# Second attention: exponentials and maxima a unit further ahead, output copy behind the exponential, output sum leading on VectorE

## The chip, the cores and the metric

The kernel runs on one core of a Trainium2 chip. TensorE (PE, with its weight loads as PEld), VectorE (DVE), ScalarE (ACT), GpSimd (POOL) and SyncE (SP) each run an instruction stream of their own, in order, and meet at semaphores. Times are device microseconds of one execution; the metric is the median of the runs. A hardware profile of one execution gives the timeline that is read here.

## The reference

Four gated residual steps on x (2 x 512 x 256) with a context (2 x 1024 x 192): a perceiver-like cross attention, a feed-forward with signed binary weights, a second cross attention, and a mixture of 16 experts. The change is in the second attention alone:

```python
q = hidden_states @ Wq          # 16 heads of 64; hidden_states: layernorm(x), 512 rows
k = encoder_hidden_states @ Wk  # 1024 context rows
v = encoder_hidden_states @ Wv
scores = jnp.einsum('bhsd,bhkd->bhsk', q, k) * scale
probs = jax.nn.softmax(scores, axis=-1)
out = jnp.einsum('bhsk,bhkd->bhsd', probs, v)
out = out.transpose(0, 2, 1, 3).reshape(B, S, H * Dh)
out = out @ Wo + bo             # then x = x + tanh(g_xattn[1]) * out
```

## The kernel before, in words

Every product is computed in parts: a float32 value is split into a high and a low half of a rounded type, and the cross products of the halves are summed in PSUM.

The second attention (`L1`, layer 1) runs over four groups of four heads and two batches: eight calls of `attention`, called rounds here. `heads(g_, more)` does the two rounds of a group. The first three groups run in a hardware loop on every engine (`Fori(0, NG1 - 1)`, waits against register values there), the last group is written out behind it (waits on constants). A round has 16 units u; a unit is one head of the group and 128 rows of queries against 1024 keys. `C` numbers the rounds for the semaphores.

The work of a unit, engine by engine:

- *scores* (TensorE, line 588, recorded as L270): four matmuls of 512 columns into a score buffer of two PSUM banks (banks 0 and 1 for even u, 3 and 4 for odd). It waits for the exponential of unit u - 2 (`expd`), which frees the buffer.
- *maximum* (VectorE, L1280): the negated row maximum of the scores, into one of two slots of `nmax`.
- *exponential* (ScalarE, L1000): exp of the scores plus that maximum into one of two halves of `probs`, with the row sum. It waits for the maximum (`maxed`) and for the turn of unit u - 2 (`turned`).
- *turn* (TensorE, L610): eight transposes of the probabilities, four into bank 6 (g_ = 0) and four into bank 2 (g_ = 1). It waits for the exponential of its own unit and for the low halves of unit u - 1 (`p_lo`), which free the banks.
- *copies* (ScalarE, L1024): two, the high halves of the turned probabilities (`p_hi`).
- *halves* (VectorE, L1291): two, the low halves (`p_lo`).
- *values* (TensorE, L621): each pair k of units is multiplied with the values in sixteen matmuls into bank 7, eight (half 0) in the even iteration and eight (half 1) in the odd one, two iterations behind the turns. Half 0 waits for the halves of unit 2k + 1 and, as bank 7 must be free, for the output sum of pair k - 1 (`o_sum`).
- *output copy* (ScalarE, L1011) and *output sum* (VectorE, L1299), once a pair: two halves of bank 7 are added. The copy waits for half 1 of the values (`pv_done`), the sum for the copy (`o_tmp`).

Before, one iteration u issues in this order:

```
TensorE: turn u; scores u+2; (from u = 15: next round's projections); values of pair u//2 - 1
ScalarE: [even u >= 4: output copy of pair u//2 - 2]; copies of u; exponential u+1; (u = 16, 17: projections)
VectorE: maximum u+1; [even u >= 4: output sum]; halves of u; (u = 16: row sums); (u = 16, 17: projections)
```

At the end of a round (all but the last) the projections of the next round are mixed in: `project` on TensorE (L270), `project_hi` on ScalarE (L1141, L1144, L1149), `project_lo` on VectorE (L1503, L1507): fourteen jobs, of which jobs 0 and 1 (queries, twelve matmuls together) and jobs 2 and 3 (keys, ten) are issued by the *filler* in iterations u = 15 and u = 16. Jobs 4 and 5 follow the last values of the round. Then come the row sums turned by TensorE (`out_rows`, L669), the normalisation (`out_norm`, L1332, which stands in VectorE's queue behind the wait for the copies of jobs 4 and 5), jobs 6 to 13, and the output projection with its halves.

SyncE issues the loads (weights of the next group, once the old ones are split by GpSimd); GpSimd splits weights, copies queries (L424) and makes the low halves of some keys (L408), and the next round's scores wait for these.

Of the kernel before, what the change touches and what calls it, by code (L numbers as in the profile page):

```python
# [34 lines left out]
UNITS = 16  # L35
# [55 lines left out]
def program(nc, stack, x_d, ctx_d, ctxT_d, mask_d, cst_d, bo_d, gbias_d, w0_d, k0_d, k1_d, k2_d, w1_d,  # L91
# [146 lines left out]
    s = {n: sem(n) for n in names}  # L238
# [330 lines left out]
    def _(pe):  # L569
# [26 lines left out]
        def attention(L, b, C, filler=None):  # L596

            U0, K0 = UNITS * C, BLOCKS * C
            G0 = L.ng * UNITS * C if L.layer == 0 else 32 * C + 32

            def turn(u, g_):
                G = G0 + L.ng * u + g_
                if g_ == 0:
                    pe.wait_ge(s["expd"], U0 + u + 1)
                if L.layer == 1 or g_ == 0:
                    first(pe, "p_lo", G - L.ng + 1)
                out = L.turn(u, g_)
                for i in range(4):
                    c = (4 * g_ + i) * P
                    last = nc.tensor.transpose(out[:, i * P:i * P + P], L.probs[:, u % 2, c:c + P], eye_ap)  # L610
                last.then_inc(s["turned"], 1)

            def values(k, half):
                hd = 2 * (k // 4) + k % 2
                if half == 0:
                    pe.wait_ge(s["p_lo"], G0 + L.ng * (2 * k + 2))
                    first(pe, "o_sum", K0 + k)
                n = L.kt // 2
                for kt in range(half * n, half * n + n):
                    for j in range(2):  # L620
                        last = mm(PS[:, 7, 0:256], L.v[:, kt, hd, :], L.pt[j][:, k % 2, kt, :],  # L621
                                  start=(kt == 0 and j == 0), stop=(kt == L.kt - 1 and j == 1))
                if half == 1:
                    last.then_inc(s["pv_done"], 1)

            if L.layer == 0:
                pe.wait_ge(s["q_twice"], HG * C + HG)
                pe.wait_ge(s["qk0_lo"], 8 * b + 5)
                pe.wait_ge(s["qk0_lo_pool"], 8 * b + 5)
                pe.wait_ge(s["qk0_scaled"], 8 * b + 8)  # L630
                pe.wait_ge(s["qlo_zeroed"], 2 * b + 2)
                for u in (0, 1):
                    if u == 1:
                        pe.wait_ge(s["v0_lo"], 12 * b + 12)
                    for n in range(L.nb):
                        scores(L, C, u, n)
            first(pe, "x_att", 2 * C - 1)
            for u in range(UNITS + 2):
                if u < UNITS:
                    for g_ in range(L.ng):  # L640
                        turn(u, g_)
                if L.layer == 0 and u + 2 == UNITS // 2:
                    pe.wait_ge(s["qk0_lo"], 8 * b + 8)
                    pe.wait_ge(s["qk0_lo_pool"], 8 * b + 8)
                if L.layer == 1 and u + 2 == UNITS // 2:
                    pe.wait_ge(s["k_lo"], 4 * (C - 1))
                if u + 2 < UNITS:
                    scores(L, C, u + 2, 0)
                    if L.layer == 1:
                        scores(L, C, u + 2, 1)  # L650
                elif filler:
                    filler(u)
                if u == 2:
                    first(pe, "x_att", 2 * C)
                    if L.layer == 1:
                        pe.wait_ge(s["ln_lo"], 4 * NB + 4)
                if u >= 2:
                    values(u // 2 - 1, u % 2)
                if u + 2 < UNITS and L.layer == 0:
                    scores(L, C, u + 2, 1)  # L660
                    scores(L, C, u + 2, 2)
# [187 lines left out]
        def heads(g_, more):  # L849

            for b in range(NB):
                C = 2 * g_ + b + 2
                nxt = b == 0 or more
                J1 = 28 * g_ + 14 * (b + 1)

                def next_projections(u):

                    if u < UNITS - 1 or u > UNITS:
                        return
                    if u == UNITS - 1 and b == 1:  # L860
                        pe.wait_ge(s["w1q_split"], g_ + 2)
                    pe.wait_ge(s["expd"], UNITS * C + u)
                    project(1 - b, J1, range(2) if u == UNITS - 1 else range(2, 4))

                attention(L1, b, C, next_projections if nxt else None)
                if nxt:
                    project(1 - b, J1, range(4, 6))
                else:
                    pe.wait_ge(s["expd"], UNITS * C + UNITS)
                    ln_turn(4 * NB + 1, LN_BANKS[0], late0)  # L870
                out_rows(C)
                if nxt:
                    project(1 - b, J1, range(6, 8))
                    first_scores(C + 1, J1, 0)
                    pe.wait_ge(s["at_norm"], 2 * C + 2)
                    project(1 - b, J1, range(8, 14))
                else:
                    pe.wait_ge(s["gw_split"], 1)
                    router(0)
                if b == 0:  # L880
                    pe.wait_ge(s["w1o_split"], g_ + 1)
                out_project(L1, b, C)
                if nxt:
                    first_scores(C + 1, J1, 1)
# [93 lines left out]
    def _(act):  # L978
# [24 lines left out]
        def attention(L, b, C, filler=None):  # L1003
            U0, K0 = UNITS * C, BLOCKS * C
            G0 = L.ng * UNITS * C if L.layer == 0 else 32 * C + 32

            def out_copy(k):
                h = k % 2
                act.wait_ge(s["pv_done"], K0 + k + 1)
                first(act, "o_sum", K0 + k - 1)  # L1010
                a_(L.tmp[DH * h:DH * h + DH, k % 2, :], PS[0:DH, 7, 0:256], ACT.Copy).then_inc(s["o_tmp"], 1)  # L1011

            if L.layer == 0:
                exp(L, C, 0)
            for u in range(UNITS + 3):
                if u >= 4 and u % 2 == 0:
                    out_copy(u // 2 - 2)
                if u < UNITS:
                    for g_ in range(L.ng):
                        G = G0 + L.ng * u + g_  # L1020
                        act.wait_ge(s["turned"], G + 1)
                        if g_ == 0:
                            first(act, "pv_done", K0 + u // 2 - 1)
                        a_(L.pt[0][:, (u // 2) % 2, 4 * g_:4 * g_ + 4, (u % 2) * P:(u % 2) * P + P],  # L1024
                           L.turn(u, g_).rearrange("p (t n) -> p t n", t=4), ACT.Copy).then_inc(s["p_hi"], 1)
                if u + 1 < UNITS:
                    exp(L, C, u + 1)
                if filler:
                    filler(u)
# [122 lines left out]
        def heads(g_, more):  # L1152
            for b in range(NB):
                C = 2 * g_ + b + 2
                nxt = b == 0 or more
                J1 = 28 * g_ + 14 * (b + 1)

                def next_projections(u):
                    project_hi(C + 1, J1, {UNITS: range(2), UNITS + 1: range(2, 4)}.get(u, ()))

                def next_norm(u):
                    if u == 2:
                        ln_root(4 * NB + 1)

                attention(L1, b, C, next_projections if nxt else next_norm)
                if nxt:
                    project_hi(C + 1, J1, range(4, 10))
                    exp(L1, C + 1, 0)
                else:
                    ln_split(3 * NB + 1, 0, LNH)  # L1170
                out_hi(L1, b, C)
                if nxt:
                    project_hi(C + 1, J1, range(10, 14))
# [32 lines left out]
    def _(dve):  # L1206
# [75 lines left out]
        def attention(L, b, C, filler=None):  # L1282
# [28 lines left out]
                        last = v.tensor_copy(dst, src.unsqueeze(3).to_broadcast([P, 2, 2, DH]))  # L1311
                    inc(last, "rspread")

            if L.layer == 0:
                maximum(L, C, 0)
            for u in range(UNITS + 3):
                if u + 1 < UNITS:
                    maximum(L, C, u + 1)
                if u >= 4 and u % 2 == 0:
                    out_sum(u // 2 - 2)  # L1320
                if u < UNITS:
                    split(u)
                if u == UNITS:
                    spread_sums()
                if filler:
                    filler(u)
# [187 lines left out]
        def heads(g_, more):  # L1514
            for b in range(NB):
                C = 2 * g_ + b + 2
                nxt = b == 0 or more
                J1 = 28 * g_ + 14 * (b + 1)

                def next_projections(u):  # L1520
                    project_lo(J1, {UNITS: range(2), UNITS + 1: range(2, 4)}.get(u, ()))

                def next_norm(u):

# [227 lines left out]
```

## Time and profile before

| | |
|---|---|
| three runs | 1255.44, 1260.61, 1258.67 us; median 1258.67 |
| the profiled execution | 1258.23 us; its span 1256.4 us |
| mean granted TensorE clock | 0.964 of 2.4 GHz |
| instructions | 20142 |
| the rounds of the second attention | first turns at 447, 520, 591, 664, 735, 806, 875 and 944 us; the last ends near 997 us |

The span is from the first to the last instruction that the profiler saw; the execution has a little around it (1.8 us). Times of the timeline count from the span's start. PE durations in it are modelled to their end and overlap their followers, so starts say more than ends. What stands in brackets behind a row is the idle time of that engine before it, and what ended it.

### The profile page before, as it was taken

Reading aid. Unit: us, or ns where it says so; the run is one execution under the profiler, and the core shown is the slowest. Engines: PE = TensorE matmul, PEld = TensorE weight load, DVE = VectorE, ACT = ScalarE, POOL = GpSimd, SP = SyncE. Lnnn points to the kernel's source line nnn. Section 1 sums busy time; section 2 is a strip of 40 time slices with the busy share of each in tenths; the row PEclk is TensorE's granted clock in tenths of the full one; section 3 lists DMA queues with packets and bytes.
Section 4 is the critical chain, followed back from the end, with each engine's and each line's share of the span. In section 5 each row is a group of like instructions: output and inputs, shape, how many; then the busy total and the mean of one; then the engine's idle time right before and its main releaser. Section 6 shows DMA issues by size and latency. Waiting matters only on the chain. (4 is left out here: it accounts for less than half of the span.)

```text
span 1256.4 us, 20142 instructions
## 1 busy us (share of the span) xinstructions
PE 1096.7 (87%) x6824; PEld 954.4 (76%) x6824; DVE 898.7 (72%) x1517; ACT 680.0 (54%) x1237; POOL 279.0 (22%) x280
## 2 busy tenths in 40 slices
PE   1869986996599789898989989899998988999998
PEld 1758876886488568787878878788887876888887
DVE  6689848998733677786878777887878755555555
ACT  3567755773211467675766767676867622222222
POOL 5050005003511310303030110403020023344432
PEclk9889998999799989999999999999999979999999
DMA  4000000003101000001000010000000003344332
GB/s 149 1 5 1 1 1 1 1 1 111 28 16 39 1 1 1 2 1 37 2 1 1 2 36 2 1 1 14 14 1 1 1 26 100 99 117 117 106 100 78
DMA packets 18045, 38.18 MB, mean 30 GB/s; under 512 B 3776, under 2 KB 10048, under 8 KB 17440
## 3 DMA queue, kind: packets, MB, share of 16 engines
q1 hardware_dynamic: 17952, 37.01, 10.1%
q8 instruction: 50, 0.82, 0.3%
q14 instruction: 43, 0.35, 0.1%
HBM read 35.76 MB, written 1.25 MB: 29 GB/s over the span
## 5 line engine op out<-in xcount | busy, mean ns | idle before, releaser
L270 PE MATMUL PS<-R 128*128 128x512 f32 (+2 forms) x2728 | 642.4, 380 | 60.1 <-DVE R L1337 14.2
L270 PEld LDWEIGHTS PS<-R 128*128 128x128 f32 x2728 | 461.2, 198 | 137.7 <-issue 32.8
L1291 DVE TENSOR_TENSOR R<-PS,R 128x512 fp32r<-128x512 f32 x352 | 225.4, 685 | 62.7 <-ACT R L1024 57.4
L1024 ACT ACTIVATE R<-PS 128x512 fp32r<-128x512 f32 x352 | 190.0, 596 | 147.2 <-PE PS L610 147.2
L610 PE MATMUL PS<-eye,FA 128*128 128x128 f32 x1408 | 189.2, 280 | 41.0 <-ACT FA L1000 31.6
L610 PEld LDWEIGHTS PS<-eye,FA 128*128 128x128 f32 x1408 | 155.5, 142 | 75.1 <-issue 26.0
L621 PEld LDWEIGHTS PS<-R 128*128 128x128 f32 x1408 | 186.1, 189 | 26.5 <-issue 11.8
L621 PE MATMUL PS<-R 128*128 128x256 f32 x1408 | 193.4, 283 | 8.7 <-DVE FB L1299 8.4
L1000 ACT ACTIVATE FA<-PS,nmax 128x1024 f32<-128x1024 f32 (+1 forms) x160 | 193.1, 1207 | 3.8 <-DVE nmax L1280 3.7
L1280 DVE TENSOR_REDUCE nmax<-PS 128x1 f32<-128x1024 f32 x128 | 155.4, 1214 | 5.8 <-issue 4.7
L424 POOL TENSOR_SCALAR R<-R 64x512 fp32r<-64x512 f32 x40 | 26.1, 654 | 437.9 <-ACT R L1141 378.0
L936 PEld LDWEIGHTS PS<-R 128*128 128x128 f32 x624 | 83.2, 195 | 11.7 <-DVE R L1586 5.5
L936 PE MATMUL PS<-R 128*128 128x256 f32 x624 | 85.5, 288 | 6.6 <-DVE R L1586 6.6
L1188 ACT ACTIVATE FA<-PS 128x512 f32<-128x512 f32 x52 | 31.1, 599 | 100.5 <-PE PS L270 100.5
L1581 DVE TENSOR_TENSOR FA<-FA 128x512 f32<-128x512 f32 x52 | 40.6, 780 | 49.8 <-ACT FA L1188 49.6
L1586 DVE TENSOR_TENSOR R<-FA,R 128x512 fp32r<-128x512 f32 x52 | 47.2, 908 | 37.0 <-ACT R L1191 36.9
L1191 ACT ACTIVATE R<-FA 128x512 fp32r<-128x512 f32 x52 | 32.9, 632 | 62.8 <-DVE FA L1581 42.1
L1470 DVE CAST R<-FA 128x512 fp32r<-128x512 f32 x32 | 21.0, 657 | 52.9 <-ACT FA L1131 52.9
L1299 DVE TENSOR_TENSOR FB<-PS,FA 64x256 f32<-64x256 f32 x80 | 34.2, 427 | 24.9 <-ACT FA L1011 22.7
L1011 ACT ACTIVATE FA<-PS 64x256 f32<-64x256 f32 x80 | 30.2, 377 | 35.0 <-PE PS L621 28.8
L1270 DVE CUSTOM_DVE_ANT_0 PS<-PS,FB 128x1024 f32<-128x1024 f32 x32 | 39.4, 1231 | 9.8 <-PE PS L270 9.7
L1131 ACT ACTIVATE FA<-PS,tg 128x512 f32<-128x512 f32 x16 | 11.0, 687 | 64.9 <-PE PS L270 64.9
(159 smaller groups left out, 1037.0 us busy)
## 6 DMA issues: line engine op xcount, KB each, us to landing
FB<-comb SPq DMA_DIRECT2D x48, 256.0 KB, 3.8
wst<-we_in SPq DMA_DIRECT2D x26, 384.0 KB, 4.0
wst<-w_in SPq DMA_DIRECT2D x4, 1024.0 KB, 5.7
wst<-w_in SPq DMA_DIRECT2D x3, 512.0 KB, 6.5
x<-x_in SPq DMA_DIRECT2D x2, 512.0 KB, 5.7
FB<-ctxT_in SPq DMA_DIRECT2D x2, 512.0 KB, 4.1
FB<-k_in SPq DMA_DIRECT2D x8, 128.0 KB, 2.5
FB<-ctxT_in SPq DMA_DIRECT2D x4, 256.0 KB, 4.0
```

The source lines that it names most:

```text
L270: last = mm(out, a, b, start=(n == 0), stop=(n == len(passes) - 1), skip_group_check=skip)
L610: last = nc.tensor.transpose(out[:, i * P:i * P + P], L.probs[:, u % 2, c:c + P], eye_ap)
L621: last = mm(PS[:, 7, 0:256], L.v[:, kt, hd, :], L.pt[j][:, k % 2, kt, :], start=(kt == 0 and j == 0), stop=(kt == L.kt - 1 and j == 1))
L936: last = mm(PS[:, 4 + T // 2, (T % 2) * D:(T % 2) * D + D], a, w, start=False, stop=False, skip_group_check=True)
L1000: a_(L.probs[:, u % 2, :], L.score[u % 2], ACT.Exp, bias=nmax[:, u % 2:u % 2 + 1], scale=1.0, accum_out=sums[:, u:u + 1]).then_inc(s["expd ...
L1024: a_(L.pt[0][:, (u // 2) % 2, 4 * g_:4 * g_ + 4, (u % 2) * P:(u % 2) * P + P], L.turn(u, g_).rearrange("p (t n) -> p t n", t=4), ACT.Copy) ...
L1270: step(v.tensor_tensor_reduce(L.score[r][:, 0:NCTX], L.score[r][:, 0:NCTX], maskbias, 1.0, -BIG, ALU.add, ALU.max, accum_out=nmax[:, 2 + r ...
L1280: inc(v.tensor_reduce(nmax[:, r:r + 1], L.score[r], AX.X, ALU.max, negate=True), "maxed")
L1291: inc(v.tensor_tensor(lo, turned, hi.bitcast(F32), ALU.subtract), "p_lo")
L1299: inc(v.tensor_tensor(at32[rows, p, qh * 256:qh * 256 + 256], PS[DH:P, 7, 0:256], L.tmp[rows, k % 2, :], ALU.add), "o_sum")
L1581: inc(v.tensor_tensor(hful[:, h, :], hcomb[:, h, :], silu[:, h, :], ALU.mult), "e_full")
L1586: inc(v.tensor_tensor(eh[:, h, 1, :], hful[:, h, :], eh[:, h, 0, :].bitcast(F32), ALU.subtract), "e_lo")
```

## The change

It touches the second attention's order of issue on three engines, and which iteration issues four projection jobs. No operation is added, removed or resized, no buffer moves, and no wait is dropped.

- TensorE: scores u+2 are issued ahead of turn u instead of behind it (with the wait for `k_lo` that belongs to unit 8).
- ScalarE: exponential u+1 leads the iteration; the output copy and the copies of u stand behind it.
- VectorE: maximum u+2 instead of u+1 in iteration u (maximum 1 ahead of the loop), and the output sum leads the iteration.
- The projections of the next round: jobs 0 and 1 in iteration 14 on TensorE and 15 on the other two engines, jobs 2 and 3 in 15 and 16; one iteration earlier on each.

The new order of an iteration:

```
TensorE: scores u+2; turn u; (u = 14, 15: projections); values of pair u//2 - 1
ScalarE: exponential u+1; [output copy]; copies of u; (u = 15, 16: projections)
VectorE: [output sum]; maximum u+2; halves of u; (u = 16: row sums); (u = 15, 16: projections)
```

```diff
--- before.py
+++ after.py
@@ -636,18 +636,20 @@
                         scores(L, C, u, n)
             first(pe, "x_att", 2 * C - 1)
             for u in range(UNITS + 2):
+                if L.layer == 1 and u + 2 == UNITS // 2:
+                    pe.wait_ge(s["k_lo"], 4 * (C - 1))
+                if L.layer == 1 and u + 2 < UNITS:
+                    scores(L, C, u + 2, 0)
+                    scores(L, C, u + 2, 1)
                 if u < UNITS:
                     for g_ in range(L.ng):
                         turn(u, g_)
                 if L.layer == 0 and u + 2 == UNITS // 2:
                     pe.wait_ge(s["qk0_lo"], 8 * b + 8)
                     pe.wait_ge(s["qk0_lo_pool"], 8 * b + 8)
-                if L.layer == 1 and u + 2 == UNITS // 2:
-                    pe.wait_ge(s["k_lo"], 4 * (C - 1))
                 if u + 2 < UNITS:
-                    scores(L, C, u + 2, 0)
-                    if L.layer == 1:
-                        scores(L, C, u + 2, 1)
+                    if L.layer == 0:
+                        scores(L, C, u + 2, 0)
                 elif filler:
                     filler(u)
                 if u == 2:
@@ -855,12 +857,12 @@
 
                 def next_projections(u):
 
-                    if u < UNITS - 1 or u > UNITS:
+                    if u < UNITS - 2 or u > UNITS - 1:
                         return
-                    if u == UNITS - 1 and b == 1:
+                    if u == UNITS - 2 and b == 1:
                         pe.wait_ge(s["w1q_split"], g_ + 2)
-                    pe.wait_ge(s["expd"], UNITS * C + u)
-                    project(1 - b, J1, range(2) if u == UNITS - 1 else range(2, 4))
+                    pe.wait_ge(s["expd"], UNITS * C + u + 1)
+                    project(1 - b, J1, range(2) if u == UNITS - 2 else range(2, 4))
 
                 attention(L1, b, C, next_projections if nxt else None)
                 if nxt:
@@ -1013,6 +1015,8 @@
             if L.layer == 0:
                 exp(L, C, 0)
             for u in range(UNITS + 3):
+                if L.layer == 1 and u + 1 < UNITS:
+                    exp(L, C, u + 1)
                 if u >= 4 and u % 2 == 0:
                     out_copy(u // 2 - 2)
                 if u < UNITS:
@@ -1023,7 +1027,7 @@
                             first(act, "pv_done", K0 + u // 2 - 1)
                         a_(L.pt[0][:, (u // 2) % 2, 4 * g_:4 * g_ + 4, (u % 2) * P:(u % 2) * P + P],
                            L.turn(u, g_).rearrange("p (t n) -> p t n", t=4), ACT.Copy).then_inc(s["p_hi"], 1)
-                if u + 1 < UNITS:
+                if L.layer == 0 and u + 1 < UNITS:
                     exp(L, C, u + 1)
                 if filler:
                     filler(u)
@@ -1156,7 +1160,7 @@
                 J1 = 28 * g_ + 14 * (b + 1)
 
                 def next_projections(u):
-                    project_hi(C + 1, J1, {UNITS: range(2), UNITS + 1: range(2, 4)}.get(u, ()))
+                    project_hi(C + 1, J1, {UNITS - 1: range(2), UNITS: range(2, 4)}.get(u, ()))
 
                 def next_norm(u):
                     if u == 2:
@@ -1311,12 +1315,14 @@
                         last = v.tensor_copy(dst, src.unsqueeze(3).to_broadcast([P, 2, 2, DH]))
                     inc(last, "rspread")
 
-            if L.layer == 0:
-                maximum(L, C, 0)
+            ahead = 1 + L.layer
+            maximum(L, C, L.layer)
             for u in range(UNITS + 3):
-                if u + 1 < UNITS:
-                    maximum(L, C, u + 1)
-                if u >= 4 and u % 2 == 0:
+                if L.layer == 1 and u >= 4 and u % 2 == 0:
+                    out_sum(u // 2 - 2)
+                if u + ahead < UNITS:
+                    maximum(L, C, u + ahead)
+                if L.layer == 0 and u >= 4 and u % 2 == 0:
                     out_sum(u // 2 - 2)
                 if u < UNITS:
                     split(u)
@@ -1518,7 +1524,7 @@
                 J1 = 28 * g_ + 14 * (b + 1)
 
                 def next_projections(u):
-                    project_lo(J1, {UNITS: range(2), UNITS + 1: range(2, 4)}.get(u, ()))
+                    project_lo(J1, {UNITS - 1: range(2), UNITS: range(2, 4)}.get(u, ()))
 
                 def next_norm(u):
```

## Rows read from the trace of the kernel before

**Rows 1.** The page's first part: busy time, share of the span, instructions.

```profile
PE 1096.7 (87%) x6824; PEld 954.4 (76%) x6824; DVE 898.7 (72%) x1517; ACT 680.0 (54%) x1237; POOL 279.0 (22%) x280
```

**Rows 2.** Timeline (start, duration, engine, line, idle before), one unit of a loop round.

```profile
672.79 0.86 PEld L610 LDWEIGHTS PS<-eye,FA 128*128 128x128 f32 x8 [0.24 <-issue]
672.79 1.09 PE L610 MATMUL PS<-eye,FA 128*128 128x128 f32 x8
673.48 1.09 ACT L1024 ACTIVATE R<-PS 128x512 fp32r<-128x512 f32 x2 [0.81 <-PE PS L610]
674.45 1.12 ACT L1000 ACTIVATE FA<-PS,nmax 128x1024 f32<-128x1024 f32 x1
675.45 0.21 ACT L1000 ACTIVATION_READ_ACCUMULATOR FA<-PS,nmax 128x1 f32 x1
675.79 1.09 PE L610 MATMUL PS<-eye,FA 128*128 128x128 f32 x8
```

**Rows 3.** Timeline, weight loads of two turns in a round of the last group.

```profile
884.02 0.85 PEld L610 LDWEIGHTS PS<-eye,FA 128*128 128x128 f32 x8 [0.16 <-ACT FA L1000]
886.94 0.85 PEld L610 LDWEIGHTS PS<-eye,FA 128*128 128x128 f32 x8 [0.16 <-ACT FA L1000]
```

**Rows 4.** Timeline, hand-offs between VectorE and ScalarE, a loop round, then the last.

```profile
592.11 1.23 DVE L1280 TENSOR_REDUCE nmax<-PS 128x1 f32<-128x1024 f32 x1 [2.38 <-issue]
593.45 1.11 ACT L1000 ACTIVATE FA<-PS,nmax 128x1024 f32<-128x1024 f32 x1 [0.57 <-DVE nmax L1280]
594.45 1.21 DVE L1280 TENSOR_REDUCE nmax<-PS 128x1 f32<-128x1024 f32 x1
...
957.42 1.11 ACT L1000 ACTIVATE FA<-PS,nmax 128x1024 f32<-128x1024 f32 x1
958.53 0.36 ACT L1011 ACTIVATE FA<-PS 64x256 f32<-64x256 f32 x1
958.92 0.43 DVE L1299 TENSOR_TENSOR FB<-PS,FA 64x256 f32<-64x256 f32 x1 [0.85 <-ACT FA L1011]
```

**Rows 5.** Timeline, the opening of a loop round, to its seventh unit.

```profile
663.77 1.03 PE L610 MATMUL PS<-eye,FA 128*128 128x128 f32 x8
663.97 1.23 DVE L1280 TENSOR_REDUCE nmax<-PS 128x1 f32<-128x1024 f32 x1 [0.17 <-PE PS L270]
...
666.79 1.09 PE L610 MATMUL PS<-eye,FA 128*128 128x128 f32 x8 [1.06 <-ACT FA L1000]
...
681.79 1.09 PE L610 MATMUL PS<-eye,FA 128*128 128x128 f32 x8
```

**Rows 6.** Timeline, the end of the same round, from turn 14 on.

```profile
705.77 1.09 PE L610 MATMUL PS<-eye,FA 128*128 128x128 f32 x8
...
708.77 1.09 PE L610 MATMUL PS<-eye,FA 128*128 128x128 f32 x8 [0.53 <-ACT FA L1000]
709.61 3.01 PE L270 MATMUL PS<-R 128*128 128x512 f32 x12
713.41 2.46 PE L270 MATMUL PS<-R 128*128 128x512 f32 x10
713.61 0.38 ACT L1011 ACTIVATE FA<-PS 64x256 f32<-64x256 f32 x1 [3.07 <-PE PS L621]
713.89 2.41 ACT L1141 ACTIVATE R<-PS 64x512 fp32r<-64x512 f32 x4
715.57 2.81 DVE L1503 SCALAR_TENSOR_TENSOR R<-PS,R 64x512 fp32r<-64x512 f32 x4
715.71 2.08 PE L621 MATMUL PS<-R 128*128 128x256 f32 x16
...
722.94 1.29 DVE L1332 TENSOR_TENSOR FB<-PS,FB 128x512 f32<-128x512 f32 x2 [1.25 <-ACT R L1146]
```

**Rows 7.** Windows of 5 us: busy (x instructions) by engine, granted clock, DMA.

```profile
515.00:520.00 5.00, 4.93 (x27) 4.87 (x28) 2.43 (x6) 0.00 (x0) 4.06 (x3) 0.69 0.01 3
...
800.00:805.00 5.00, 2.98 (x25) 3.01 (x26) 3.96 (x7) 0.90 (x4) 4.92 (x2) 1.00 0.01 3
```

## The prediction

> **What bounds the kernel now.** I read the page first: TensorE is busy for 87% of the span and VectorE for 72% [rows 1]. That is an average over stages with different limits, so it doesn't settle what the second attention waits for. I call one call of that attention a round (eight of them, 16 units each). From the timeline I took one unit from the middle of a round [rows 2]. The next turn starts 3.00 us after this one, and the reader can follow one ring through the rows: turn at 672.79, ScalarE's two copies from 673.48 (0.69 later, when the first four transposes are done), the exponential of the next unit at 674.45 (0.97 later), its sum read out at 675.66, the next turn at 675.79 (0.13 later). 0.69 + 0.97 + 1.21 + 0.13 = 3.00, so the ring has no slack. The exponential waits in ScalarE's queue behind the copies of the turn before it, and the next turn waits for the exponential. The first six rounds run in a hardware loop. In the last group the same ring takes 2.92 [rows 3], 0.08 less.
>
> Is TensorE full? The weight loads stand still 0.24 us ahead of each turn [rows 2] and 0.16 in the last group [rows 3]. 3.00 − 0.24 and 2.92 − 0.16 both give 2.76 us as what TensorE needs for a unit. The Trainium skill ("Trainium Kernel Development and Optimization", Performance Expectations) says that matmul busy time is a bad measure of nearness to the limit, as matmuls are pipelined, and that weight-load busy time is a good one. By the page's rule the floor is the 2.76 of the weight loads; by matmul busy time it would be about 2.92 and the sum below would shrink to the first rival.
>
> **The steady unit after.** TensorE now does scores u+2, turn u, values; ScalarE exponential u+1, output copy, copies of u; VectorE output sum, maximum u+2, the two halves of u. The exponential needed by turn u+1 is asked for before turn u's copies, so the ring above is gone. What replaces it? I looked for rings that close in the new order. The tightest runs over two units: output sum, maximum, two halves, maximum, exponential (it waits for that maximum), output copy (now queued behind the exponential), next output sum. From the rows of hand-offs [rows 4]: the sum 0.43 (958.92); maximum to next maximum with both halves between 2.34 (592.11 to 594.45); the maximum 1.23 and 0.11 until the exponential begins (593.45); exponential to output copy 1.11 (957.42 to 958.53); copy 0.36; 0.03 to the sum. That is 5.61 for two units, 2.81 for one, just above TensorE's 2.76. So a loop unit goes from 3.00 to 2.81. In the last group hand-offs are some 0.08 shorter, so there I take 0.13 as the gain of a unit. Bounds: 2.76 (TensorE) below; above, 3.00, if each of the six hand-offs of the new ring costs the 0.13 of [rows 2] and the matmuls that release the copy come late. I take the ring's 2.81, as its terms are all rows of adjacent instructions.
>
> I count units 6 to 13 of every round here: 6 × 8 × 0.19 = 9.1 and 2 × 8 × 0.13 = 2.1, together 11.2 us.
>
> **The opening of a round.** Before, turn 0 to turn 6 takes 18.0 us [rows 5], or 17.8 with the gap of 0.24 taken off. In the new order, laid out by hand from the durations above with scores 2 at 0: maximum 1 ends at 1.4 (it starts 0.20 after, rows 663.77 and 663.97 of that group), exponential 1 runs 1.5 to 2.7, scores 3 starts at 2.8. ScalarE copies unit 0 only behind that exponential, so VectorE's halves of unit 0 run 3.3 to 4.6, turn 1 starts at 4.0 (its second half at 4.6), turn 2 at 6.3 (second half at 6.9). TensorE idles at these places much as it did before turn 1 (1.06, [rows 5]). From unit 3 on it is nearly gapless: turn 3 at 9.3, turn 4 at 12.0, values behind the first output sum at 12.9, turn 5 at 14.8, unit 6 at 16.7. The gain is 1.1 a round, 8.8 for eight. Bounds: 0, if VectorE's late halves cost all that the early scores win, and 2.0, the two gaps of about 1 us.
>
> **The end of a round.** Here the edit costs. Seven rounds project for the next one. The first two projections move to unit 14, the next two to unit 15. Put turn 14 at 0 [rows 6]. TensorE: turn 0.84 (708.77 to 709.61), twelve matmuls and the eight of values 3.80 (709.61 to 713.41), so turn 15 starts at 4.64; ten matmuls 2.30 (713.41 to 715.71) and 0.95 of values, so it is ready for values 7 at 8.7. But values 7 needs output sum 6. VectorE has four halves of the moved projections queued ahead of that sum, and ScalarE has their copies queued behind the copies of unit 15 and ahead of output copy 6. Copies of unit 15 start at 4.64 + 0.69, the projection's at 6.3; the first job is out after half of 2.41, at 7.5; VectorE's four take 2.81, to 10.3; the sum 0.43, to 10.8. So TensorE waits 2.1 us, and values 7 starts at 10.8 where it started at 9.9 before (715.71). Turn 14 itself, with no scores to cover it, waits up to 0.3 for the halves of unit 13. The next projections, whose copies lead to the normalisation at 722.94 [rows 6], start that much later; part of it is won back, as ScalarE now stands idle where it was working without a break. I take a loss of 1.0 a round, 7.0 for seven; bounds 0 (all won back) and 2.1 (the whole wait stays).
>
> **At no cost.** The wait for the key halves of GpSimd ahead of scores 8 moves ahead of turn 6, and that for the split weights from unit 15 to unit 14; both are met long before, as GpSimd is done with them in the first units of a round. If they weren't, TensorE would stand with its whole queue. No DMA moves, and no instruction of SP's or GpSimd's queue. GpSimd's copies of the queries are released about 1 us earlier, beside work that doesn't use them. The last round has no projections; its norm on VectorE and the two table loads cost the same in either order, give or take 1 us.
>
> **The sum.** 11.2 + 8.8 − 7.0 = 13.0 us. The profiled execution took 1258.2 us (0.4 under the median of 1258.7), so 1245.2.
>
> **The rivals.**
> - *TensorE is full already.* Its matmuls are busy for nearly the whole unit, and in the last group a unit takes 2.92. If that is the floor, loop units gain 0.08 (48 × 0.08 = 3.8), the last group nothing, and the openings 0.6 each (4.8); less 7.0 for the ends: 1256.6. Against it stands the gap in the weight loads [rows 2, 3].
> - *A new ring as long as the old one.* The output copy behind the exponential, the sum ahead of the maximum: if that ring takes 3.00 a unit, only openings and ends are left, 1258.2 − 8.8 + 7.0 = 1256.4. For it: it needs only 0.07 more at each of its six hand-offs. Against: rows show 0.03 to 0.13.
> - *The end gives its wait back.* If the projections' earlier start pays for the stall, the sum is 20.0: 1238.2. Against it: ScalarE's last copies still wait for a projection that TensorE can't start before values 7.
> - *Slower: the clock at the end of a round.* TensorE's 2.1 us of idleness before values 7 could lower its clock. At 515 to 520 the granted clock is 0.69, a mean of its two levels (1.2 and 2.4 GHz), right behind a wait of 2.4 us; at 800 to 805, behind a like wait, it is 1.00 [rows 7]. So it happens behind some waits of this size. What follows the stall is 2.08 of values and 2.30 of projections; at half clock they take up to 4.4 us more. It decides where an end costs more than 2.9 us (the 1.0 and 13.0 / 7): with the whole 4.4 in each of seven rounds, the time is 1245.2 + 30.8 = 1276. [...]
>
> **How the numbers follow.** Forecast 0.55, TensorE full 0.15, the new ring 0.12, the end given back 0.10, slower 0.08. 0.5% (6.3 us) is about what a measurement of this kernel can tell from no change. The forecast with bounds (2.76 to 2.87 a unit, ends 0.5 to 1.5) spans 1239 to 1251 and is faster; so is the end given back. The two rivals near 1256.5 are within 0.5%. Faster 0.65, same 0.27, slower 0.08. The range reaches from the end given back to the two middle rivals, 1237 to 1257, and leaves out the slower case and tails.
>
> **What would show it.** Right: turns 2.8 us apart in loop rounds, exponential u+1 starting before the copies of u, output sum directly behind output copy; in each of seven rounds a TensorE wait of about 2 us ahead of values 7, put down to VectorE's output sum. Wrong: turns still 2.92 to 3.00 apart, with TensorE waiting for the output sum or for the halves of VectorE in each unit; or windows behind the new stall with a granted clock well under 1.

## The result and the profile after

The changed kernel takes 1253.18 us (median of six runs, 1246.27 to 1256.10), the kernel before 1259.13 beside it: a ratio of 0.9955, interval 0.9936 to 0.9975. In a second set it was 1253.62 against 1257.01, 0.9988 (0.9966 to 1.001). So it is faster by 3 to 6 us, about what can be told from no change; the second interval includes 1. I had forecast 13.0.

The profiled execution of the changed kernel took 1246.27, the fastest of its six, with a granted clock of 0.970 where the others had 0.960 to 0.966. Its distance of 12 us to the profile of before is therefore no measure of the change, and I compare the stage itself: from the first instruction of TensorE behind the first exponential (turn 0 before, scores 2 in the new order) to the transposes of L575 behind the last round. Two rows of the kernel before, then the same two places of the changed one:

```profile
446.99 1.09 PE L610 MATMUL PS<-eye,FA 128*128 128x128 f32 x8 [0.63 <-ACT FA L1000]
996.55 1.04 PE L575 MATMUL PS<-eye,FA 128*128 128x128 f32 x8
```

```profile
443.22 1.20 PE L270 MATMUL PS<-R 128*128 128x512 f32 x4 [0.72 <-ACT FA L1002]
989.32 1.03 PE L575 MATMUL PS<-eye,FA 128*128 128x128 f32 x8
```

That is 549.6 us before and 546.1 after. A profile from the second set shows 447.06 to 993.19, again 546.1. The stage gains 3.5 us. (From turn 0 to the same end it would be 545.1 and a gain of 4.5, but scores 2 now stand ahead of turn 0, and their 1.0 us has to be counted.)

The page's first part, beside [rows 1], shows next to nothing: the same instruction counts, TensorE at 88% of the span and VectorE at 72%, the busy times within 1%.

Two units of a loop round and a part of the next two, the timeline of the changed kernel (start, duration, engine, line, idle before); it answers to [rows 2, 4]:

```profile
672.92 1.09 PE L270 MATMUL PS<-R 128*128 128x512 f32 x4
673.88 0.38 ACT L1013 ACTIVATE FA<-PS 64x256 f32<-64x256 f32 x1
674.29 0.43 DVE L1303 TENSOR_TENSOR FB<-PS,FA 64x256 f32<-64x256 f32 x1 [0.55 <-ACT FA L1013]
674.75 1.23 DVE L1284 TENSOR_REDUCE nmax<-PS 128x1 f32<-128x1024 f32 x1
676.00 1.29 DVE L1295 TENSOR_TENSOR R<-PS,R 128x512 fp32r<-128x512 f32 x2
...
676.75 0.42 PEld L610 LDWEIGHTS PS<-eye,FA 128*128 128x128 f32 x4 [0.26 <-DVE R L1295]
677.21 1.21 DVE L1284 TENSOR_REDUCE nmax<-PS 128x1 f32<-128x1024 f32 x1
677.34 0.42 PEld L610 LDWEIGHTS PS<-eye,FA 128*128 128x128 f32 x4 [0.18 <-DVE R L1295]
677.44 1.20 ACT L1028 ACTIVATE R<-PS 128x512 fp32r<-128x512 f32 x2 [0.23 <-PE PS L610]
...
678.53 1.11 ACT L1002 ACTIVATE FA<-PS,nmax 128x1024 f32<-128x1024 f32 x1
679.62 0.37 ACT L1013 ACTIVATE FA<-PS 64x256 f32<-64x256 f32 x1
680.03 0.43 DVE L1303 TENSOR_TENSOR FB<-PS,FA 64x256 f32<-64x256 f32 x1 [0.41 <-ACT FA L1013]
680.48 1.22 DVE L1284 TENSOR_REDUCE nmax<-PS 128x1 f32<-128x1024 f32 x1
...
682.82 1.21 DVE L1284 TENSOR_REDUCE nmax<-PS 128x1 f32<-128x1024 f32 x1
...
684.14 1.11 ACT L1002 ACTIVATE FA<-PS,nmax 128x1024 f32<-128x1024 f32 x1
685.37 0.38 ACT L1013 ACTIVATE FA<-PS 64x256 f32<-64x256 f32 x1
685.78 0.43 DVE L1303 TENSOR_TENSOR FB<-PS,FA 64x256 f32<-64x256 f32 x1 [0.55 <-ACT FA L1013]
```

The old ring is gone and a new one of two units stands in its place, through the links that I had named: output sum 674.29, maximum, halves, maximum, exponential 678.53, output copy 679.62, output sum 680.03. It takes 5.74 us, where I had 5.61, and the next one 5.75 (680.03 to 685.78). TensorE waits for it in every second unit (the 0.26 and 0.18 of the weight loads, for VectorE's halves). From scores 8 (672.92) to scores 15 (693.04) are 20.12 / 7 = 2.87 us a unit.

The opening and the end of the same round; they answer to [rows 5, 6]:

```profile
656.95 1.03 PE L610 MATMUL PS<-eye,FA 128*128 128x128 f32 x8
...
673.85 1.03 PE L610 MATMUL PS<-eye,FA 128*128 128x128 f32 x8
...
702.59 2.41 ACT L1145 ACTIVATE R<-PS 64x512 fp32r<-64x512 f32 x4
703.81 2.81 DVE L1509 SCALAR_TENSOR_TENSOR R<-PS,R 64x512 fp32r<-64x512 f32 x4 [0.28 <-ACT R L1145]
705.29 0.38 ACT L1013 ACTIVATE FA<-PS 64x256 f32<-64x256 f32 x1 [0.29 <-PE PS L621]
706.65 0.42 DVE L1303 TENSOR_TENSOR FB<-PS,FA 64x256 f32<-64x256 f32 x1
707.13 2.77 PE L621 MATMUL PS<-R 128*128 128x256 f32 x16 [1.87 <-DVE FB L1303]
709.70 3.46 PE L270 MATMUL PS<-R 128*128 128x512 f32 x10
```

Turn 0 to turn 6 takes 16.90 us (18.02 before). At the end values 7 waits 1.87 us for the output sum, which stands behind four halves of the moved projections; such a wait of 1.86 to 1.97 stands at the same place in all seven rounds that project.

In this round the stall was followed by something else: sixteen matmuls of values took 2.77 and the projections 3.46 (2.18 and 2.46 behind the same stall in another round). The windows of the changed kernel right behind two of its stalls, and the one with the wait ahead of the output projection (columns as in [rows 7], the granted clock third from the right):

```profile
705.00:710.00 5.00, 3.13 (x20) 2.92 (x19) 4.84 (x11) 2.70 (x6) 2.49 (x4) 0.84 0.01 2
710.00:715.00 5.00, 5.00 (x28) 4.31 (x28) 1.82 (x4) 3.22 (x7) 1.07 (x1) 0.82 0.00 0
780.00:785.00 5.00, 5.00 (x24) 4.51 (x22) 4.02 (x8) 1.30 (x4) 0.49 (x1) 0.66 0.00 0
795.00:800.00 5.00, 4.28 (x25) 4.31 (x26) 2.66 (x6) 0.00 (x0) 4.65 (x4) 0.72 0.00 0
```

So the clock fell to its lower level for a while; I call that a dip. One dip costs some 1.5 us (from values 7 at 707.13 to the first matmuls of jobs 6 to 13 at 714.69 are 7.56 us, 6.01 in a round without a dip). The profile of before has two dips between its rounds, the two of the changed kernel three each. Three of these six stand right behind the new stall, which was there fourteen times. One more dip stands in the opening of the first round in both profiles of the changed kernel (granted clock 0.76 and 0.79 at 450 to 455), and not in that of before (1.00).

The stage piece by piece, from the starts of turns and scores in the timelines of both:

| piece | before | after | gain | forecast |
|---|---|---|---|---|
| openings, turn 0 to 6, eight | 149.6 | 141.5 | 8.1 | 8.8 |
| unit in a loop round (48 counted) | 3.00 | 2.87 | 6.0 | 9.1 |
| unit in the last group (16) | 2.93 | 2.89, 2.88 | 0.7 | 2.1 |
| ends, from the eighth of these units to the next turn 0: five | 28.74 | 29.90 | −5.8 | with the next: −7.0 |
| the two ends in the last group | 27.40 | 28.62 | −2.4 | |
| tail of the last round | | | 0.4 | 0 |
| dips of the clock between rounds | 2.6 | 4.8 | −2.2 | 0 |
| scores 2 ahead of the first turn 0 | 0 | 1.0 | −1.0 | 0 |
| sum | | | 3.8 | 13.0 |

Ends are those without a dip; turn 14 has no scores ahead of it any more and starts 0.67 before the eighth unit is over, which is taken off. As the pieces run from turn to turn, the scores that now lead the very first turn are a piece of their own. The dip in the first opening is counted in the openings. The sum of 3.8 stands against 3.5 measured.

### The profile page after: what moved, and what is told of

Read it like the earlier page. It is cut to its first block and busy times, and to the rows that moved or that the text cites. A ratio compares the mean times of both kernels' runs of the same rounds, so it can differ in the third digit from the quotient of the medians.

```text
span 1244.5 us, 20138 instructions
## 1 busy us (share of the span) xinstructions
PE 1091.2 (88%) x6824; PEld 945.1 (76%) x6824; DVE 899.6 (72%) x1517; ACT 683.1 (55%) x1237; POOL 277.8 (22%) x280
## 3 DMA queue, kind: packets, MB, share of 16 engines
HBM read 35.76 MB, written 1.25 MB: 30 GB/s over the span
## 5 line engine op out<-in xcount | busy, mean ns | idle before, releaser
L270 PE MATMUL PS<-R 128*128 128x512 f32 (+2 forms) x2728 | 632.4, 376 | 69.7 <-DVE R L1343 14.2
L270 PEld LDWEIGHTS PS<-R 128*128 128x128 f32 x2728 | 458.0, 196 | 152.2 <-issue 34.4
L1028 ACT ACTIVATE R<-PS 128x512 fp32r<-128x512 f32 x352 | 193.3, 597 | 85.5 <-PE PS L610 84.8
L621 PE MATMUL PS<-R 128*128 128x256 f32 x1408 | 204.1, 291 | 21.3 <-DVE FB L1303 21.0
L621 PEld LDWEIGHTS PS<-R 128*128 128x128 f32 x1408 | 180.5, 191 | 33.8 <-issue 15.1
L610 PE MATMUL PS<-eye,FA 128*128 128x128 f32 x1408 | 192.1, 279 | 12.9 <-ACT FA L1002 5.0
L610 PEld LDWEIGHTS PS<-eye,FA 128*128 128x128 f32 x1408 | 160.3, 142 | 51.1 <-DVE R L1295 16.0
L938 PEld LDWEIGHTS PS<-R 128*128 128x128 f32 x624 | 82.9, 195 | 11.7 <-DVE R L1592 5.5
L938 PE MATMUL PS<-R 128*128 128x256 f32 x624 | 85.2, 287 | 6.6 <-DVE R L1592 6.6
L1476 DVE CAST R<-FA 128x512 fp32r<-128x512 f32 x32 | 25.8, 807 | 51.4 <-ACT FA L1135 51.4
L408 POOL TENSOR_TENSOR R<-FA,R 64x512 fp32r<-64x512 f32 x32 | 41.1, 1284 | 36.5 <-ACT FA L1153 34.1
```

Of the source, the lines that this page charges most:

```text
L270: last = mm(out, a, b, start=(n == 0), stop=(n == len(passes) - 1), skip_group_check=skip)
L408: g.tensor_tensor(L1.k[other, 2 + h, cols], pair1_keys[n][rows, :], L1.k[rows, 2 + h, cols].bitcast(F32), ALU.subtract).then_inc(s["k_lo"], 1)
L938: last = mm(PS[:, 4 + T // 2, (T % 2) * D:(T % 2) * D + D], a, w, start=False, stop=False, skip_group_check=True)
```

## The experiments

The runs are of three sets, on three chips. The kernel before took 1257.56 in the first, 1257.01 in the second, 1259.55 in the third. The changed kernel itself ran in the second, so its 1253.6 beside runs of the other sets is good to such differences.

**Projections back.** The changed kernel with the next round's projections where they were before.

```
-  if u < UNITS - 2 or u > UNITS - 1:
+  if u < UNITS - 1 or u > UNITS:
...
-  project_hi(C + 1, J1, {UNITS - 1: range(2), UNITS: range(2, 4)}...
+  project_hi(C + 1, J1, {UNITS: range(2), UNITS + 1: range(2, 4)}...
...
```

> The new order of units kept, the four projection jobs back in the iterations where they were (15 and 16 on TensorE, 16 and 17 on the other two). Theory A (the early projections cost 1.0 us at each of seven round ends, by the wait of 1.9 us ahead of values 7): the wait shrinks to a few tenths, each end is 1.0 us shorter, the time is 7 us under the changed kernel's 1253, about 1246, ratio to the kernel before about 0.990. Theory B (the wait is won back later, and the small gain has another cause): the same as the changed kernel, 1251 to 1255. Theory C (the wait also lowers the clock behind it in some rounds, 1.5 us each time): more than 7 us, with a mean granted clock above the 0.960 to 0.970 of the changed kernel's runs.

Measured: 1244.93 us, ratio 0.9894 (0.9863 to 0.9925). TensorE no longer waits ahead of values 7, and turn 14 to the thirty matmuls behind the normalisation takes 18.22 us (19.52 in the changed kernel, 626.37 to 645.89). Units stay at 2.87. Moving the projections is a loss by itself, of some 8.7 us (1253.6, the median of all 18 runs of the changed kernel, less 1244.9).

**Output copy first.** The changed kernel with ScalarE's output copy ahead of the exponential again.

```
+  if u >= 4 and u % 2 == 0:
+      out_copy(u // 2 - 2)
   if L.layer == 1 and u + 1 < UNITS:
       exp(L, C, u + 1)
-  if u >= 4 and u % 2 == 0:
-      out_copy(u // 2 - 2)
```

> One part undone: on ScalarE the output copy stands ahead of the exponential again; all else as changed. Theory A (the unit of 2.87 us is the ring output sum, maximum, halves, maximum, exponential, output copy, which measures 5.74 for two units): the ring opens, the output sum comes about 1.1 us earlier in each even unit, the unit falls towards TensorE's 2.76; 8 rounds of about 10 units by 0.1 are 8 us, so about 1245. Theory B (TensorE's own waits for the low halves set the unit, or TensorE is full at 2.87): no change, 1251 to 1255. Theory C (the exponential now waits for the output copy and that for the values, so the old ring is back in another form): units of 2.95 or more, 1258 or more.

Measured: 1243.60 us, ratio 0.9885 (0.9852 to 0.9917), 10 us less than the changed kernel. Two units' scores in its timeline, with VectorE and ScalarE around them:

```profile
600.51 1.09 PE L270 MATMUL PS<-R 128*128 128x512 f32 x4
601.64 1.23 DVE L1284 TENSOR_REDUCE nmax<-PS 128x1 f32<-128x1024 f32 x1 [0.17 <-PE PS L270]
602.78 1.28 DVE L1295 TENSOR_TENSOR R<-PS,R 128x512 fp32r<-128x512 f32 x2
603.26 1.09 PE L270 MATMUL PS<-R 128*128 128x512 f32 x4
603.46 0.38 ACT L1013 ACTIVATE FA<-PS 64x256 f32<-64x256 f32 x1 [0.30 <-PE PS L621]
603.87 1.11 ACT L1002 ACTIVATE FA<-PS,nmax 128x1024 f32<-128x1024 f32 x1
604.09 0.43 DVE L1303 TENSOR_TENSOR FB<-PS,FA 64x256 f32<-64x256 f32 x1
604.54 1.23 DVE L1284 TENSOR_REDUCE nmax<-PS 128x1 f32<-128x1024 f32 x1
605.80 1.29 DVE L1295 TENSOR_TENSOR R<-PS,R 128x512 fp32r<-128x512 f32 x2
```

A unit takes 2.75 us, the same from 595.00 to 622.54 (ten units, 27.54). With the copy ahead, the output sum no longer waits for an exponential and the two-unit ring doesn't close; TensorE stands nowhere in a unit. So 2.75 is its floor, the 2.76 that I had read from the weight loads of before.

**The stall filled.** The changed kernel with seven matmuls of 512 columns by a zero tile ahead of values 7; their result is not used.

```
+  if L.layer == 1 and filler and u == UNITS:
+      for _ in range(7):
+          mm(PS[:, 5, :], zero, LNH[:, 0, 0:512], start=True, stop=True)
```

> The changed kernel with seven matmuls of 512 columns added in each of seven rounds ahead of values 7, into a bank nobody reads then; they fill 1.66 us of the 1.88 us that TensorE waits there. Theory A (the wait lowers the clock behind it in some rounds): the windows behind the filled wait all show a granted clock of 1.00, the mean clock rises, and the time falls by 1.5 us for each dip taken away, 3 to 8 us in all. Theory B (the clock falls for other reasons, or as often with the matmuls as without): 1251 to 1256, the mean clock as before.

Measured: 1254.45 us, ratio 0.9963 (0.9945 to 0.9981), no different from the changed kernel. Its timeline at one stall, and windows behind two of them:

```profile
709.30 1.78 PE L661 MATMUL PS<-R 128*128 128x512 f32 x7
711.32 0.86 PE L621 MATMUL PS<-R 128*128 128x256 f32 x5 [0.24 <-DVE FB L1306]
```

```profile
705.00:710.00 5.00, 5.00 (x33) 4.44 (x31) 3.25 (x5) 3.84 (x8) 0.61 (x1) 1.00 0.00 0
780.00:785.00 5.00, 4.76 (x30) 3.94 (x29) 4.81 (x12) 3.01 (x6) 2.49 (x4) 1.00 0.00 0
```

No dip follows a filled stall, and the mean granted clock over the twelve runs is 0.9634 against 0.9615 over the 18 of the changed kernel and 0.9641 over 40 of the kernel before. The profiled stage is 2.5 us shorter (543.6 from scores 2). Of this 0.9 lies in the opening of the first round, which takes 18.26 where the changed kernel's took 19.20: this profile has no dip there (1.00 at 450 to 455), and nothing shows that the filling of later stalls has to do with that. Some 1.5 are left for the ends, and the time of the whole kernel does not show them: the means are 1253.5 and 1254.1. So the dips behind the stall are real, but they are not where the missing gain went.

**Values first.** The changed kernel with what leads to output sum 6 moved forward; the projections stay early. On TensorE the second half of values 6 goes ahead of the second pair of moved projections (jobs 2 and 3). On ScalarE and VectorE output copy 6 and output sum 6 go ahead of the first pair's copies and halves.

```
-  elif filler:
+  elif filler and (L.layer == 0 or u != UNITS - 1):
       filler(u)
...
   if u >= 2:
       values(u // 2 - 1, u % 2)
+  if L.layer == 1 and filler and u == UNITS - 1:
+      filler(u)
...
+  if L.layer == 1 and u == UNITS - 1:
+      out_copy(UNITS // 2 - 2)
...
+  if L.layer == 1 and u == UNITS - 1:
+      out_sum(UNITS // 2 - 2)
...
```

The copy and the sum are left out in iteration 16, where they stood.

> The new order of units and the early projections kept, but the wait ahead of values 7 mended: TensorE does the values of iteration 15 ahead of jobs 2 and 3, and output copy 6 and output sum 6 stand in iteration 15, ahead of the copies and low halves of jobs 0 and 1. Theory A (the loss at the end is the wait for output sum 6 behind the projection's low halves): the wait is gone, ScalarE works without a break from the copies of unit 15 on, each end is 1.9 us shorter than the changed kernel's, 13 us in seven rounds, about 1240, ratio about 0.985. Theory B (the end is set elsewhere, by ScalarE's copies of jobs 4 and 5 in any order): within 2 us of the first experiment.

Measured: 1242.11 us, ratio 0.9875 (0.9846 to 0.9904). Its timeline at the end of a round:

```profile
707.38 2.46 PE L270 MATMUL PS<-R 128*128 128x512 f32 x10
707.58 0.38 ACT L1015 ACTIVATE FA<-PS 64x256 f32<-64x256 f32 x1 [0.30 <-PE PS L621]
708.14 0.43 DVE L1307 TENSOR_TENSOR FB<-PS,FA 64x256 f32<-64x256 f32 x1
709.08 2.81 DVE L1515 SCALAR_TENSOR_TENSOR R<-PS,R 64x512 fp32r<-64x512 f32 x4 [0.51 <-ACT R L1149]
709.67 2.08 PE L621 MATMUL PS<-R 128*128 128x256 f32 x16
```

The output sum (708.14) is now over before the projection's halves (709.08), and values 7 (709.67) follows jobs 2 and 3 with no wait. Ends without a dip, turn 14 to the next turn 0, take 29.03 to 29.34 us (30.57 in the changed kernel). The early projections were no fault: the order behind them was.

**Both mends.** The changed kernel with the output copy first and with what leads to output sum 6 moved forward, as above; values 7 itself still follows jobs 2 and 3.

> Both mends together: ScalarE's output copy ahead of the exponential again, and values 7 with output copy 6 and output sum 6 ahead of the moved projections. Theory A (the missing gain has two independent places, the steady units and the ends): units at 2.755 us and no stall ahead of values 7, so the two gains add up: 1253.2 - 9.6 - 11.1 = about 1232.5 (1229 to 1236), ratio to the kernel before 0.980. Rival B (one limit behind both: when units get shorter, the ends can't give theirs, as VectorE and ScalarE then arrive later at unit 14): about 1241, no better than the better one alone.

Measured: 1231.92 us, ratio 0.9795 (0.977 to 0.982); once more in the third set 1232.41, 0.9786 (0.9755 to 0.9817). The two gains over the changed kernel, 10.0 and 11.5, add up: 21.7. Units are at 2.75, and of the 21.0 us that values waited for the output sum in the changed kernel's profile 6.7 are left.

**The changed kernel again.**

> The changed kernel once more, beside the others. Theory A (the 6 us between the medians are the size of the change): 0.994 to 0.997 of the kernel before, about 1252, units 2.87 us. Rival B (the changed kernel's profiled execution at 1246 is its true size and its other five were a clock's accident): 0.990, about 1246.

Measured: 1253.62 us, 0.9988 (0.9966 to 1.001), twelve runs from 1250.40 to 1262.07. Neither theory's number: the median is where it was, the gain beside this set's kernel before is smaller. That the 1246 of its first profile was the true size is out. One dip of its profile stands right behind a stall again (values 7 at 500.69 take 3.69 us, 2.18 in rounds without a dip).

**The sum behind the maximum.** The changed kernel with VectorE's order as it was in this one point.

```
-  if L.layer == 1 and u >= 4 and u % 2 == 0:
-      out_sum(u // 2 - 2)
   if u + ahead < UNITS:
       maximum(L, C, u + ahead)
-  if L.layer == 0 and u >= 4 and u % 2 == 0:
+  if u >= 4 and u % 2 == 0:
       out_sum(u // 2 - 2)
```

> The changed kernel with the output sum behind the maximum on VectorE in the second attention, as it was before; all else as changed. Theory A (the sum has to lead, because the maximum it would stand behind waits for scores that TensorE now does first in the same unit, and the values right behind the turn need the sum): the sum ends 0.2 + 1.23 + 0.43 = 1.9 us after the scores, the turn 1.0 after them, so TensorE waits 0.6 to 0.9 us in every second unit: units of 3.05 to 3.15 on the mean, about 1263 to 1272. Rival B (the sum's place costs nothing, and it is the ring through sum and maximum that makes the units 2.87): units at 2.76, about 1244.

Measured: 1297.78 us, ratio 1.0327 (1.0301 to 1.0353), more than I had expected. Its timeline:

```profile
621.50 1.23 DVE L1284 TENSOR_REDUCE nmax<-PS 128x1 f32<-128x1024 f32 x1 [0.34 <-PE PS L270]
622.75 0.43 DVE L1303 TENSOR_TENSOR FB<-PS,FA 64x256 f32<-64x256 f32 x1
623.24 1.22 PE L621 MATMUL PS<-R 128*128 128x256 f32 x8 [0.90 <-DVE FB L1303]
```

Values wait 0.90 us in every second unit, two units take 6.69 (616.55 to 623.24). The mechanism is the expected one: the sum stands behind a maximum of scores that TensorE has only just finished. I had 3.05 to 3.15 for a unit, and it is 3.35: without the wait the values start 0.24 before the turn's modelled end, so the wait costs 1.14. Of the change's parts the sum's lead is what the early scores can't do without.

**A wait filled ahead of the output projection, with both mends.** The first try put ten matmuls there in every second round of a pair.

```
+  if L.layer == 1 and b == 1:
+      for _ in range(10):
+          mm(PS[:, 6, :], zero, LNH[:, 0, 0:512], start=True, stop=True)
   pe.wait_ge(s["at_lo"], 2 * C + 2)
```

> The kernel with both mends, and ten matmuls of 512 columns by a zero tile in the 2.42 us wait ahead of the output projection in every second round; their results are overwritten. Theory A (the clock's dips follow the longest idle stretches of TensorE): no window of 440 to 990 after such a place falls below 0.95, and each dip spared gives 1.5 us: 2 to 4 us faster than the kernel with both mends alone. Rival B (a dip comes about as often whatever fills this wait): the same time within 1 us, and the dips lie elsewhere.

Measured: 1234.73 us, 2.8 more than with both mends alone. It missed its place: in these rounds the wait is 1.06 us, and the 2.46 us of matmuls overran it; the 2.42 stood in the other rounds as before. Of these three unfilled waits two had a dip behind them and one had none. The second try has `b == 0` in that line.

> The kernel with both mends, and ten matmuls of 512 columns by a zero tile in the 2.42 us wait ahead of the output projection; the run before had them in the other rounds, whose wait there is 1.06 us. Their results are overwritten. Theory A (dips of the granted clock follow TensorE's longest idle stretches, and each costs 1.5 us): no window of 440 to 990 below 0.95, ends of rounds at 29.0 us everywhere, and 2 to 4.5 us less than the kernel with both mends alone, which has three dips there, each behind this wait. Rival B (a dip comes about as often whatever fills this wait): the same time within 1 us, dips elsewhere.

> The kernel with both mends once more, beside the filled one. Both theories: 1230 to 1234 us, ratio 0.978 to 0.982, with about three dips behind the 2.42 us waits.

Measured: 1229.46 us filled, ratio 0.9758 (0.9732 to 0.9784), against 1232.41 with both mends alone on the same chip: 3.0 less, though the five runs of each overlap (1227.34 to 1230.42, 1228.10 to 1235.55). Two of the three places in the kernel with both mends, then the same two in the filled one:

```profile
510.00:515.00 5.00, 2.58 (x14) 2.41 (x13) 3.87 (x6) 1.56 (x5) 4.46 (x2) 0.72 0.00 0
785.00:790.00 5.00, 4.91 (x26) 4.86 (x27) 2.28 (x6) 0.00 (x0) 4.09 (x3) 0.66 0.00 0
```

```profile
510.00:515.00 5.00, 4.96 (x33) 4.20 (x32) 3.90 (x6) 2.64 (x8) 3.38 (x2) 1.00 0.00 0
785.00:790.00 5.00, 5.00 (x37) 4.61 (x36) 3.68 (x7) 0.02 (x1) 3.68 (x3) 1.00 0.00 2
```

The three ends concerned fall from 30.27, 30.43 and 30.51 us to 28.98, 28.95 and 28.96. One dip came elsewhere within the attention, in the opening of the fifth round (0.67 at 725 to 730), so "none" was too much, and the stage as a whole is 2.3 us shorter. The filler also stands in the last group's first round, where the wait is only 1.27 us, and that end is 0.8 longer (28.40, 27.61).

## Why the prediction went as it did

*Direction and mechanism.* The old ring went, a two-unit ring through output sum, maximum, exponential and output copy came, openings got shorter, and values 7 waits for output sum 6 behind the moved projections' halves; so far I had worked it out. The sum missed: 13.0 forecast, 3.5 in the stage, 3 to 6 in the medians.

*The step that failed: the steady unit.* "That is 5.61 for two units, 2.81 for one" is 5.74 and 2.87; so 11.2 became 6.7, nearly half of the 9.5 that are missing. In the last group I had taken hand-offs as 0.08 shorter, but a unit is no shorter there (2.88 to 2.89). Link by link, forecast and measured for the ring from 674.29 to 680.03: sum to maximum 0.43, 0.46; maximum to next maximum 2.34, 2.46; from there to the exponential 1.34, 1.32; exponential to output copy 1.11, 1.09; copy to sum 0.39, 0.41. Nearly all lies in one link: the halves start 1.25 us behind the first maximum's start (674.75, 676.00).

In the next ring (680.03 to 685.78) it is another link. There the maxima are 2.34 apart, as forecast (680.48, 682.82), and the exponential is 1.23 ahead of the output copy (684.14, 685.37). The two kinds of ring take turns, and the pairs tell them apart. In the changed kernel's profile the halves start 1.25 or 1.26 behind the maximum's start in all 16 units where the sum ahead of it is that of an odd pair, and 1.14 in all 24 where it is that of an even one. The output copy starts 1.22 or 1.23 behind the exponential for all 24 odd pairs that stand there, and 1.09 for all 24 even ones. In the program, copy and sum of pair k work on `rows = slice(DH * h, DH * h + DH)` with `h = k % 2`: the odd pairs write the upper 64 partitions. So every ring holds one link that is 0.12 longer than my row for it. My row for the copy, 958.53 [rows 4], is that of an even pair; the odd pair behind it stood in the same trace of before, 1.23 behind its exponential:

```profile
963.76 1.12 ACT L1000 ACTIVATE FA<-PS,nmax 128x1024 f32<-128x1024 f32 x1 [0.37 <-DVE nmax L1280]
...
964.99 0.38 ACT L1011 ACTIVATE FA<-PS 64x256 f32<-64x256 f32 x1
```

Why the odd pairs start later, by their partitions or by the buffer slot that alternates with them, is not settled.

I also said of the old ring that it goes because the exponential is asked for before the copies. That is true of unit u + 1; but exponential u + 2 still stands behind the copies of u in ScalarE's queue. In the rows above it starts at 678.53, directly behind those copies (677.44, two of them) and 0.11 after its maximum is over: two rings close at the same moment, one through the maximum and one through halves, turn and copies. I had looked for one. Both run through the exponential, the output copy and the sum, and putting the copy first opens both, which is why that run reached 2.75.

*Openings:* 8.1 of 8.8. The first round gained nothing, with a dip of the clock in it (19.25 before, 19.20 after, 18.26 in the profile that has no dip there); the others gained 0.8 to 1.8 where I had 1.1.

*Ends:* 8.2 lost for 7.0; 1.87 of wait for the 2.1 forecast, 1.2 kept where I took 1.0. The runs that undo it, in two ways, and the one with both mends show it. "The end gives its wait back" is out with that.

*The rivals.* "TensorE is full already" is out: units of 2.75 were reached, what I had read from the weight loads as 2.76. The Trainium skill ("Trainium Kernel Development and Optimization", Performance Expectations) prefers weight-load busy time to matmul busy time, and the runs agree. "A new ring as long as the old one" (1256.4) came halfway: the ring costs 0.12 more a unit than TensorE needs. The slower rival's mechanism does happen, in three of fourteen stalls, at 1.5 us where I took up to 4.4 in each; eleven stalls of the same length had no dip behind them. All dips between the rounds (three in this profile, two of them behind the stall, against two before) were 2.2 us against the forecast, whose sum had put them at nothing. That it explains the spread from 3.4 to 6.0 between the two sets of medians was not tested.

## What to carry to other kernels

When an order is changed to open a ring, list every ring that closes in the new one, also those through the other queues that the same engine serves, and read each link from every kind of instruction that runs in it: here even and odd pairs differ by 0.11 to 0.14 us at a link, and rows that held no odd pair made the ring too short. A step moved earlier takes its whole queue along: what stood behind it on the slower engines (here an output sum behind four halves) is late by that, and putting the small urgent thing first gave back all of it. Here both mends together made 1232 of 1257, four times the change's own gain or more, with nothing computed differently.

## What the hardware showed unexpectedly

Ten matmuls whose result is thrown away made the fastest kernel of this study: 1229.46 against 1232.41 us, with a granted clock of 1.00 where the unfilled wait of 2.42 us had a dip behind it. Unfilled, a dip follows that wait in three loop rounds of three in each of two profiles of the kernel with both mends, in two of three in the kernel before, and in three of six in the two profiles of the changed kernel. The shorter stall of 1.87 was followed by one in three of fourteen. Filling waits that are shorter than the filler (1.06 us against 2.46) cost 2.8 us instead. And two instructions with the same shapes start 0.11 to 0.14 us sooner or later behind their neighbour by whether an even or an odd pair is at work, on VectorE and on ScalarE alike.
